# Conv3 of a fused ConvNet block on 64 array rows instead of 128

**Profile.** The page is one execution under the profiler, slowest core; times in us unless marked ns, Lnnn a source line. Parts: engine busy times, 40 slices in busy tenths (PEclk is TensorE's granted clock), DMA queues, the critical chain, the costliest instruction groups (busy, mean ns, idle before and its releaser), DMA issues.

```text
span 169.1 us, 4071 instructions; the slowest of 8 cores (168.0 to 169.1 us)
## 1 busy us (share of the span) xinstructions
PE 157.1 (93%) x1281; PEld 100.4 (59%) x1281; DVE 138.0 (82%) x542; ACT 102.0 (60%) x214; POOL 115.6 (68%) x287
## 2 busy tenths in 40 slices
PE   7989879999989999999999999999999999987960
PEld 3444435546465776848577684857576666765730
DVE  1687665999999896998979799694988979499972
ACT  3059945474958677785867778596644444356730
POOL 8578704261907979696978969696969999485700
PEclk9999999999999999999999999999999999999996
DMA  4668751426160512436261503122130202002264
GB/s 138 133 216 263 173 116 68 86 80 143 47 143 4 88 71 56 105 119 151 112 131 41 166 2 126 41 109 55 55 108 25 87 0 110 0 4 110 82 278 184
DMA packets 6725, 17.03 MB, mean 101 GB/s; under 512 B 944, under 2 KB 2992, under 8 KB 6704
## 3 DMA queue, kind: packets, MB, share of 16 engines
q1 hardware_dynamic: 6560, 16.62, 34.4%
q10 hardware_dynamic: 144, 0.15, 0.4%
HBM read 7.19 MB, written 6.42 MB: 80 GB/s over the span
## 4 chain that ended last, share of the span: by engine, by line
PE 83%; DMA 5%; ACT 4%; DVE 2%; issue 2%; POOL 1%; SPq 1%; DVEq 0%; ACTq 0%; POOLq 0%
PE p L424 19%; PE p L446 16%; PE pm L499 11%; PE p L499 8%; PE p L399 7%; PE pt L380 7%; PE ph L486 5%; PE p L531 3%; PE p L438 3%; DMA x_sb<-x_dram 3%; DMA win<-win 2%; PE pm L354 1%; POOL z_sb L888 1%; PE ph L463 1%; ACT win L670 1%
## 5 line engine op out<-in xcount | busy, mean ns | idle before, releaser
L874 POOL TENSOR_SCALAR o_sb<-o_sb,rs_sb 128x128 f32<-128x128 f32 x98 | 51.9, 542 | 3.3 <-DVE feat L1107 3.1
L888 POOL TENSOR_SCALAR z_sb<-x_sb,rs_sb 128x128 f32<-128x128 f32 x60 | 33.7, 574 | 2.7 <-POOL rs_sb L862 2.7
L424 PE MATMUL p<-win,late_sb 128*32 128x448 f32 x336 | 34.3, 539 | 1.1 <-DMA win<-win 1.1
L446 PE MATMUL p<-w_sb,h_sb 128*128 128x128 f32 (+1 forms) x224 | 28.9, 287 | 0.0
L713 ACT ACTIVATE h_sb<-ph 123x512 f32<-123x512 f32 (+1 forms) x38 | 19.8, 522 | 14.8 <-PE ph L486 14.5
L858 POOL TENSOR_SCALAR rs_sb<-stats 128x14 f32<-128x14 f32 x19 | 4.5, 238 | 35.3 <-DVE rs_sb L1059 35.3
L446 PEld LDWEIGHTS p<-w_sb,h_sb 128*128 128x128 f32 (+1 forms) x224 | 24.4, 177 | 5.8 <-issue 2.4
L1013 DVE BATCH_NORM_STATS2 stats<-x_sb 128x6 f32<-128x256 f32 x56 | 21.7, 414 | 5.9 <-DMA x_sb<-x_dram 5.9
L424 PEld LDWEIGHTS p<-win,late_sb 128*32 128x32 f32 x336 | 10.8, 109 | 20.0 <-issue 19.6
L1022 DVE BATCH_NORM_STATS2 stats<-o_sb 128x6 f32<-128x256 f32 x56 | 21.9, 417 | 0.1
L670 ACT ACTIVATE win<-p,bn_bias,bn_scale 64x448 f32<-64x448 f32 x28 | 20.2, 720 | 2.9 <-PE p L399 2.4
(11 more groups left out here) (108 smaller groups left out, 248.4 us busy)
## 6 DMA issues: line engine op xcount, KB each, us to landing
out_dram<-o_sb SPq DMA_DIRECT2D x14, 448.0 KB, 2.8
x_sb<-x_dram SPq DMA_DIRECT2D x13, 448.0 KB, 4.8
win<-win SPq DMA_DIRECT2D x24, 114.0 KB, 2.3
late_sb<-late_dram SPq DMA_DIRECT2D x1, 608.0 KB, 5.2
win<-win SPq DMA_DIRECT2D x4, 85.5 KB, 2.3
x_sb<-x_dram SPq DMA_DIRECT2D x1, 256.0 KB, 3.1
x_sb<-x_dram SPq DMA_DIRECT2D x1, 192.0 KB, 4.6
early_sb<-early_dram ACTq DMA_DIRECT2D x1, 145.0 KB, 3.3
```

The lines of the kernel that those rows point to most:

```text
L424: last = nc.tensor.matmul(p2[32 * b:32 * b + 32, 0:NH].rearrange("p (k a) -> p k a", k=NK), v2_sb[:, h, dx + 1, HALF * o:HALF * o + HALF], ...
L446: last = nc.tensor.matmul(p3[lo - P * j:hi - P * j, P * j:P * j + P], h2_sb[:, lo - NH * o:hi - NH * o], w3_sb[:, o], start=False, stop=Tr ...
L874: last = nc.gpsimd.tensor_scalar(o_sb[:, v, j], o_sb[:, v, j], rs_sb[:, w, 2, NJ + j:NJ + j + 1], rs_sb[:, w, 1, NJ + j:NJ + j + 1], ALU.m ...
L888: last = nc.gpsimd.tensor_scalar(z_sb[:, v, j], x_sb[:, v, j], rs_sb[:, v, 0, j:j + 1], rs_sb[:, v, 1, j:j + 1], ALU.mult, ALU.add)
```

**Timings so far.**

- median time: 170.97 us
- profiled execution, its time: 170.98 us
- its span, slowest core: 169.1 us
- spans of the 8 cores: 168.0 to 169.1 us
- TensorE matmul busy: 157.1 us, 93%
- VectorE busy: 138.0 us, 82%
- GpSimd busy: 115.6 us, 68%
- ScalarE busy: 102.0 us, 60%
- share of the chain that ended last: TensorE: 83%
- of it conv2 (line 424), conv3 (446), its bias (438): 19%, 16%, 3%

**Computes.**

```python
x = x + conv_block(ln_c(x))        # x: 32 x 56 x 56 x 128, float32
t = tokens(x)
t = t + ffn(ln_t(t))               # small 3-layer nets of 40 units on values picked from each token

def conv_block(x):                 # BN: folded into a scale and a shift per channel
    h = relu(bn1(conv1x1(x, w1)))          # 128 -> 64 channels
    h = relu(bn2(conv3x3(h, w2, groups=32)))   # 64 -> 64
    h = bn3(conv1x1(h, w3))                # conv3: 64 -> 128
    return relu(h + x)
```

**Patch.** Each conv3 matmul now contracts over 64 rows: even-row tokens on partitions 0 to 63, odd-row tokens on 64 to 127, in turn. While one half writes tiles 0 to 2 (the first PSUM bank), the other writes tiles 4 to 6 (the second); tile 3 is shared, each half writing its own 64 tokens. The two bias matmuls are one on either half. The weights lose their zero blocks, and `bias3` holds the shift's three parts on both halves, through a wider `shift3`.

```diff
-L_L0 = L_W3 + NO * C
+L_L0 = L_W3 + C
-        shift3 = sb("shift3", [P, 3], BF16)
+        shift3 = sb("shift3", [P, NO, CM], BF16)
-        w3_sb = sb("w3_sb", [P, NO, C])
+        w3_sb = sb("w3_sb", [P, C])
...
-                    nc.tensor.matmul(p3[0:3, 512:512 + C], shift3[:], ident_bf[:], start=True, stop=True).then_inc(bn3_psum, 1)
+                    nc.tensor.matmul(p3[:, 512:512 + C], shift3[:].rearrange("p o n -> p (o n)"), ident_bf[:], start=True, stop=True).then_inc(bn3_psum, 1)
...
-                    for lo, hi in ((0, 512), (512, NT)):
-                        nc.tensor.matmul(p3[:, lo:hi].rearrange("p (j c) -> p j c", c=C), ones_bf[:],
-                                         bias3[:, None, :].to_broadcast([P, (hi - lo) // C, C]), start=True, stop=True, skip_group_check=True)
+                    for o, lo, hi in ((0, 0, 512), (1, 512, NT)):
+                        rows = slice(CM * o, CM * o + CM)
+                        nc.tensor.matmul(p3[:, lo:hi].rearrange("p (j c) -> p j c", c=C), ones_bf[rows],
+                                         bias3[rows, None, :].to_broadcast([CM, (hi - lo) // C, C]), start=True, stop=True, skip_group_check=True)
                     pe.wait_ge(h2_ready, g + 1)
-                    for j in range(NJ):
+                    for n in range(NJ // 2 + 1):
                         for o in range(NO):
 
+                            rows = slice(CM * o, CM * o + CM)
+                            j = n + 4 * o if n < NJ // 2 else NJ // 2
                             lo, hi = max(P * j, NH * o), min(P * (j + 1), NH * (o + 1))
-                            if lo < hi:
-                                last = nc.tensor.matmul(p3[lo - P * j:hi - P * j, P * j:P * j + P], h2_sb[:, lo - NH * o:hi - NH * o], w3_sb[:, o],
-                                                        start=False, stop=True, skip_group_check=True)
+                            last = nc.tensor.matmul(p3[lo - P * j:hi - P * j, P * j:P * j + P], h2_sb[rows, lo - NH * o:hi - NH * o], w3_sb[rows],
+                                                    start=False, stop=True, skip_group_check=True)
                     last.then_inc(c3_psum, 1)
...
-                nc.gpsimd.memset(bias3[:], 0.0).then_inc(rings_cleared, 1)
+                nc.gpsimd.memset(shift3[:], 0.0).then_inc(rings_cleared, 1)
...
-                    nc.vector.tensor_tensor(w3_sb[:], w3_raw, p3[:, None, 0:C].to_broadcast([P, NO, C]), ALU.mult).then_inc(setup_steps, 1)
-                    nc.vector.tensor_copy(bias3[0:3], p3[0:3, 512:512 + C]).then_inc(setup_steps, 1)
+                    nc.vector.tensor_tensor(w3_sb[:], w3_raw, p3[:, 0:C], ALU.mult).then_inc(setup_steps, 1)
+                    nc.vector.tensor_copy(bias3[:], p3[:, 512:512 + C]).then_inc(setup_steps, 1)
```

More of the change, by code:

```diff
@@ L135, in build @@
         v2_sb = late_sb[:, L_V2:L_W3].rearrange("p (h d m) -> p h d m", h=2, d=3)
-        w3_raw = late_sb[:, L_W3:L_L0].rearrange("p (o c) -> p o c", o=NO)
+        w3_raw = late_sb[:, L_W3:L_L0]
         l0_raw = late_sb[0:FB, L_L0:L_L1]
@@ L951, in fold_conv3 @@
                     shift = bn_bias[:, BN_SCALE3:BN_SCALE3 + 1]
-                    nc.vector.tensor_copy(shift3[:, 0:1], shift).then_inc(setup_steps, 1)
+                    dve.wait_ge(rings_cleared, N_CLEARED)
+                    nc.vector.tensor_copy(shift3[:, :, 0], shift.to_broadcast([P, NO])).then_inc(setup_steps, 1)
                     dve.wait_ge(setup_steps, 4)
-                    nc.vector.tensor_tensor(shift3_rest[:], shift, shift3[:, 0:1], ALU.subtract).then_inc(setup_steps, 1)
+                    nc.vector.tensor_tensor(shift3_rest[:], shift, shift3[:, 0, 0:1], ALU.subtract).then_inc(setup_steps, 1)
                     dve.wait_ge(setup_steps, 5)
-                    nc.vector.tensor_copy(shift3[:, 1:2], shift3_rest[:]).then_inc(setup_steps, 1)
+                    nc.vector.tensor_copy(shift3[:, :, 1], shift3_rest[:].to_broadcast([P, NO])).then_inc(setup_steps, 1)
                     dve.wait_ge(setup_steps, 6)
-                    nc.vector.tensor_tensor(shift3[:, 2:3], shift3_rest[:], shift3[:, 1:2], ALU.subtract).then_inc(setup_steps, 1)
+                    nc.vector.tensor_tensor(shift3[:, :, 2], shift3_rest[:].to_broadcast([P, NO]), shift3[:, :, 1], ALU.subtract).then_inc(setup_steps, 1)
                 def split_conv3(_):
                     dve.wait_ge(late_loaded, 16)
-                    dve.wait_ge(rings_cleared, N_CLEARED)
                     dve.wait_ge(bn3_psum, 1)
-                    nc.vector.tensor_tensor(w3_sb[:], w3_raw, p3[:, None, 0:C].to_broadcast([P, NO, C]), ALU.mult).then_inc(setup_steps, 1)
-                    nc.vector.tensor_copy(bias3[0:3], p3[0:3, 512:512 + C]).then_inc(setup_steps, 1)
+                    nc.vector.tensor_tensor(w3_sb[:], w3_raw, p3[:, 0:C], ALU.mult).then_inc(setup_steps, 1)
+                    nc.vector.tensor_copy(bias3[:], p3[:, 512:512 + C]).then_inc(setup_steps, 1)
                 def split_layer0(_):
@@ L1463, in _place @@
         early[:, first:first + part.size // P] = part.reshape(P, -1)
[L1464 to L1467, removed]
+    w3 = np.tile(f["w3"].reshape(CM, C), (NO, 1))
+    for first, rows, part in ((L_V2, P, v2), (L_W3, P, w3), (L_L0, FB, l0), (L_L1, UNITS * U0, l1), (L_L2, UNITS * U1, l2)):
         late[:rows, first:first + part.size // rows] = part.reshape(rows, -1)
```

**Effect.** The kernel now needs 4.1% less time.

The changed kernel takes 163.88 us (median of 4 runs, 163.57 to 164.25) where the kernel before, beside it, takes 170.93: 7.05 us or 4.1% less, ratio 0.9589 (95% interval 0.9566 to 0.9612). The profiled execution's slowest core spans 162.4 us instead of 169.1.

What follows compares the result with a forecast made beforehand. The prediction took TensorE to bound the kernel where the change acts. From 171.0 us it took 5.6 (3.2 from eight groups, 2.4 from six others), giving 165.4 us, range 162.5 to 171.2.

Steps and rivals of the forecast that it cites:

- What bounds the kernel: Around conv3, TensorE bounds the kernel: 9.82 us from one bias matmul to the next, with no wait of TensorE listed.
- The main cause: In conv3, neighbouring matmuls on different row halves overlap nearly fully, so conv3 falls from 1.90 to about 1.1 us.
- The saving in a group: Conv3 at about 1.1 us, bias at 0.25, 0.15 for emptying the array: about 0.8 us saved per group.
- The 0.15 us: Estimated cost per group of emptying the array at both ends of the bias and conv3.
- The wait for ScalarE: The transpose after conv3 waits for ScalarE's copy, so eight groups give about 0.4 us each, 3.2 us.
- the last term: Six groups at the start and end give 0.4 of their 0.8 us, 2.4 us; loads, VectorE and last chain bind.
- The bias: The two bias matmuls before conv3 fall from 0.38 to 0.25 us a group.
- The strongest way to the other side: Conv3 loads of the halves queue; conv3 stays 1.90 us, 14 groups pay emptying: 171.5 to 173 us; chance of slower 0.15.

**Why the prediction was right, and where its sizes were off.**

The forecast was 165.4 us (162.5 to 171.2); measured were 163.88 us, against 170.93 before.

**What bounds the kernel.** The prediction took TensorE as the bound around conv3, with no idle time in a 9.82 us steady step (one in which the transpose of `yt_sb` follows conv3). That held: the time saved there reached the end wherever no other engine stood in the way.

**The main cause** of the 7.05 us is that matmuls on the upper and on the lower 64 rows run side by side when they are neighbours in program order. The forecast rested on this, and the runs show it. Conv3's records by form (first pair of numbers: rows and columns of the array that one fills), the kernel before and then the changed one:

```profile
L446 PE MATMUL p<-w_sb,h_sb 128*128 128x128 f32 x168 | 24.7, 283 | 0.0
L446 PE MATMUL p<-w_sb,h_sb 128*64 128x128 f32 x56 | 6.2, 298 | 0.0
```

```profile
L448 PE MATMUL p<-w_sb,h_sb 64*128 64x128 f32 x168 | 12.3, 272 | 0.0
L448 PE MATMUL p<-w_sb,h_sb 64*64 64x128 f32 x56 | 6.1, 295 | 0.0
```

The records that fill all 128 columns kept TensorE busy for 24.7 us and now for 12.3. On the chain, the sixteen records of a group take 1.08 to 1.11 us instead of 1.90. With the same matmuls on the same rows, banks and data, but all of the upper half ahead of all of the lower, the full-width records took 24.6 us, conv3 2.30 us a group and the kernel 177.12 us. So half the rows by themselves bring nothing. That this order was even slower than the kernel before is due to tile 3, the fourth of the seven token tiles of a group. It has two matmuls of 64 columns each, which run side by side on different columns in both kernels (6.2 and 6.1 us busy) and did not when the order drew them apart (12.0 us).

The overlap is not only of loads with matmuls: the four records of 256 float32 columns in layer 1 follow each other 215 ns apart (four in 0.86 us), which is 108 ns for 128 columns, and conv3's full-width records now start 50 and 61 ns apart by turns. Two must stream at once. Taking turns between two PSUM banks is not what does it: the two bias matmuls went to different banks in the kernel before too and started 0.22 us apart on 128 rows; on the two halves they start within 0.01 us. The Trainium skill (TensorE: Matmul & The Clock Gate, Part 3, "Packing small matmuls") says that small matmuls placed on different tiles of the array, different row groups among them, run concurrently; this case agrees, with 24.6 against 12.3 us, a factor of 2.0 for two halves.

One thing changed beside the rows: tile 3 stood in the middle of conv3 and now comes last. Before, the record behind it started 0.20 us after it and the next one 0.21 us later, where full-width records follow each other at 0.11. From these starts, an estimated 0.1 to 0.2 us of a group's saving is due to this move; no run separates it.

**The saving in a group.** The prediction had conv3 at 1.1 us, the bias at 0.25 and 0.15 us for emptying the array, 0.8 us saved. Measured on the chain of the late groups, the last three: conv3 1.08, bias 0.27, so 1.35 instead of 2.28 us, 0.93 saved. The 0.15 us came from no row; the runs showed 0.18. Ahead of the bias, layer 0's matmul and the bias start 0.31 us apart where they were 0.22 apart. Behind conv3, in a steady step in which nothing waits, the next matmul starts 0.20 us after conv3's last record where it was 0.11. In the late groups the latter was 0.20 before too, as the neighbour there, layer 2, works on column strips. The Trainium skill (TensorEngine Tiling (Array Packing), Key Properties) has it that a change of tiling mode drains TensorE; the trace agrees, with these two times 0.09 us. So 0.8 us was right for the steady steps, which gave 0.81 once nothing waited in them (9.82 to 9.01 us), and low for the late ones.

**The wait for ScalarE.** The prediction foresaw it: the transpose of `yt_sb` follows ScalarE's copy, ScalarE's run of 1.65 us starts ahead of conv3 and keeps its length, so only about 0.4 of the 0.8 us would come through. Measured: 0.32 of 0.81, with 0.39 us of idle time at that transpose in every steady step. With that wait taken away, by moving the transpose behind two later matmuls and ScalarE's copy ahead of two others, the step went from 9.51 to 9.01 us and the kernel to 160.59 us; the same moves in the kernel before gave 170.83, no difference from 170.93.

**The step that was mis-sized** is the last term, for the groups in which no such transpose follows conv3: "The six others ... I take 0.4 us of their 0.8", 2.4 us. First, there are seven steady groups, not eight, and seven others, not six. The seven steady ones gave 2.25 us (0.32 each) where eight at 0.4 were to give 3.2. The seven others gave 4.45 us. The last three gave their full 0.93 us and 0.3 more by the end, 3.09 us: in those steps ScalarE's copy ends about 1 us before the transpose starts, and the last chain, though no longer bound by TensorE all the way, starts earlier by what TensorE saved. The group just ahead of the steady ones gave 0.80. Only the first three fell short: 0.80 us together, less 0.24 by which the first began later on this core. The first of them gave its full 0.93, and the two behind it lost 0.13, held by other engines. There the chain now runs through VectorE and GpSimd, and TensorE waits for GpSimd's normalised tiles, as the changed kernel's timeline shows:

```profile
37.78 0.96 PE L380 MATMUL pt<-early_sb,z_sb 128*128 128x128 f32 x7 [0.53 <-POOL z_sb L890]
...
42.20 2.46 PE L424 MATMUL p<-win,late_sb 128*32 128x448 f32 x24 [1.22 <-issue]
```

For the second wait, 1.22 us, the profile names no releaser. The trace's DMA landings point to one: conv2 needs rows of `win` that a DMA copies, the last piece of that copy landed at 42.11 us, and conv2 starts at 42.20. On core 5 the same piece landed at 41.19 and conv2 started at 41.28. In the kernel before it landed at 42.15, and TensorE, busy until then, started conv2 at 42.49 without waiting for it. Why that piece lands so late, 1.8 us behind the rest of its copy on core 6, stays open.

So the two errors partly cancel, which is luck: 0.95 us too much in the steady groups and 2.05 too little in the others, and the sum, 5.6, fell 1.1 short of the 6.7 us of span.

**The bias** was given 0.13 us of the gain. With the two bias matmuls alone put back on all rows the kernel took 165.14 us, and a late group 0.26 us more: conv3 then pays 0.15 us behind the full array.

**The strongest way to the other side** was that loads of the two halves queue behind each other, so that conv3 would stay at 1.90 us. It did not happen: the loads still last 189 ns each, and sixteen pass in about 1.1 us. Its price of 171.5 to 173 us does not follow from its own terms: 14 times 0.15 less 14 times 0.13 on top of 171.0 is 171.3. That price also lay above the stated range, which ended at 171.2.

**What to carry to other kernels.**

Where a matmul contracts over 128 rows only because zeros pad it, splitting it on the array's halves can double its pace, but the halves have to alternate in program order: in blocks by half, the full-width records took as long as the padded ones (24.6 against 24.7 us). Keep narrow matmuls that share the array next to each other too: drawn apart, they cost 5.8 us, and the kernel took 177.1 us against 170.9 before. Ahead of making a stage of the bounding engine shorter, look for what the next instruction on it waits for and how long that has already been ready; here it was ready 0.43 us early, and the step had 0.81 to give. Moving that instruction, and ScalarE's copy with it, was worth nothing before the change and 3.3 us after it, half as much as the change itself. Stages where no other engine is waited for give the full saving and should be counted so: here the last three did, and two of the first did not.

**What the runs showed of the hardware that was not expected.**

- Float32 records of 64 rows and 128 columns on one half of the array go at the pace of those on 128 rows: starts 0.11 us apart in both, 24.6 against 24.7 us busy for 168. By turns on both halves each half keeps that pace, and the 168 take 12.3 us, so the overlap is as good as complete.
- Two matmuls of 64 columns on different columns start within 0.01 us of each other when they are neighbours; 56 such records take 6.1 us, and 12.0 us when they stand apart.
- Two bias matmuls of 64 rows, of 512 and 384 columns, are followed by conv3 0.18 us after the first starts (84.25 to 84.43); on 128 rows it was 0.38 us. With the bias on 128 rows and conv3 on halves, conv3 itself takes 1.23 us instead of 1.08.
- Whether the two halves can run side by side at 128 columns when both write to one PSUM bank was not tried.
